# Both halves of expert 3's second layer as seven block products, with the second norm between their gates

**Profiler page.** How to read it: one execution, slowest core, us unless ns; L and a number is a source line. 1 busy time by engine, 2 the same in 40 slices (tenths; PEclk the granted TensorE clock), 3 DMA queues, 4 the chain that set the end, 5 groups by cost and what they waited for, 6 DMA issues and landing times.

```text
span 3873.8 us, 56599 instructions; the slowest of 8 cores (3854.2 to 3873.8 us)
## 1 busy us (share of the span) xinstructions
PE 3755.5 (97%) x18518; PEld 1720.5 (44%) x18518; DVE 1879.8 (49%) x3442; ACT 1488.8 (38%) x2457; POOL 317.6 (8%) x605
## 2 busy tenths in 40 slices
PE   6979999999999999999999999999999899999999
PEld 3534444444444444444444444444444344444444
DVE  1663545375355546454335545464326544434264
ACT  2343424243443244444442344435341352253413
POOL 1100000000000000000000000000000000000000
PEclk9989999999999999999999999999999999999999
DMA  9876866646776945345453645345443563453334
GB/s 183 159 179 128 245 154 197 156 147 154 157 165 142 287 144 153 135 118 135 115 117 112 219 154 137 140 116 155 110 107 96 193 188 110 120 139 100 106 85 158
DMA packets 136247, 572.83 MB, mean 148 GB/s; under 512 B 13337, under 2 KB 19869, under 8 KB 131614
## 3 DMA queue, kind: packets, MB, share of 16 engines
q0 software_dynamic: 86544, 408.47, 43.9%
q1 hardware_dynamic: 46592, 151.53, 10.6%
q10 hardware_dynamic: 2830, 9.23, 0.8%
HBM read 610.60 MB, written 120.06 MB: 189 GB/s over the span
## 4 chain that ended last, share of the span: by engine, by line
PE 88%; DMA 5%; DVE 3%; issue 2%; ACT 1%; SPq 0%; another core or an unknown queue 0%; ACTq 0%; DVEq 0%; POOL 0%; POOLq 0%
PE p L856 36%; PE p L802 23%; PE p L453 14%; PE p L1005 6%; PE p L594 3%; PE p L938 3%; PE p L464 1%; DMA stmp<-wmod 1%; PE p L540 1%; DMA ml_seven<-hA 1%; PE p L463 1%; DMA wring<-ml_seven 1%; DMA xz<-x_fm 1%; DMA x_sc<-xz 0%; PE p L573 0%
## 5 line engine op out<-in xcount | busy, mean ns | idle before, releaser
L802 PE MATMUL p<-u,wring 128*128 128x512 bf16 x4352 | 952.5, 379 | 1.5 <-ACT stmp L1350 1.5
L856 PE MATMUL p<-hbuf,wring 128*128 128x512 bf16 x3328 | 823.5, 380 | 23.1 <-DVE hbuf L1923 10.3
L802 PEld LDWEIGHTS p<-u,wring 128*128 128x128 bf16 x4352 | 425.6, 98 | 515.0 <-issue 1.9
L1242 ACT ACTIVATE p<-p 128x512 f32<-128x512 f32 x252 | 146.8, 583 | 968.3 <-DVE gtmp L1762 418.3
L856 PEld LDWEIGHTS p<-hbuf,wring 128*128 128x128 bf16 x3328 | 323.0, 98 | 414.5 <-issue 35.7
L856 PE MATMUL p<-modx,wring 128*128 128x512 bf16 x1664 | 429.4, 381 | 6.4 <-ACT p L1242 5.8
L1953 DVE TENSOR_TENSOR sT<-p,sT 128x512 f32<-128x512 f32 x144 | 99.6, 692 | 399.4 <-PE p L856 372.1
L1737 DVE SCALAR_TENSOR_TENSOR acc<-gtmp,dcols,acc 128x512 f32<-128x512 f32 x384 | 283.5, 743 | 0.0
L856 PEld LDWEIGHTS p<-modx,wring 128*128 128x128 bf16 x1664 | 161.2, 98 | 211.8 <-issue 25.0
L453 PE MATMUL p<-hbuf,wring 128*128 128x512 bf16 x1024 | 231.1, 383 | 2.9 <-DVE u L2150 1.4
L1005 PE MATMUL p<-u,wring 128*128 128x512 bf16 x1024 | 224.3, 379 | 0.0
(11 more groups left out here) (263 smaller groups left out, 4404.3 us busy)
## 6 DMA issues: line engine op xcount, KB each, us to landing
wring<-w_split POOLq DMA_DIRECT2D x96, 896.0 KB, 6.3
wring<-w POOLq DMA_DIRECT2D x96, 512.0 KB, 7.2
wring<-ml_split POOLq DMA_DIRECT2D x48, 896.0 KB, 5.3
wring<-m_split POOLq DMA_DIRECT2D x36, 896.0 KB, 5.8
wring<-ml POOLq DMA_DIRECT2D x56, 512.0 KB, 8.5
wring<-m_sc POOLq DMA_DIRECT2D x44, 512.0 KB, 5.8
wring<-f_split POOLq DMA_DIRECT2D x24, 896.0 KB, 5.6
wring<-c POOLq DMA_DIRECT2D x40, 512.0 KB, 7.0
```

Of the source, the lines that this page charges most:

```text
L802: m = t.matmul(p[:], w[:, k, :], u[:, k, half(n)], start=k == 0, stop=k == 15)
L856: m = t.matmul(p[:], w[:, k * 128:(k + 1) * 128], moving[:, k, :], start=start and k == 0, stop=k == 3, skip_group_check=True)
L1242: s.activation(out, P[bank_of[key + (bank,)]][:], AF.Copy).then_inc(S["act"], sig(key + (name,)))
```

**Starting point.**

| | before |
|---|---|
| median of 3 runs | 3889.4 us (3879.19 to 4508.69) |
| profiled execution, its own time | 3875.33 us |
| its span on the slowest core | 3873.8 us (all cores: 3854.2 to 3873.8) |
| TensorE matmuls busy | 3755.5 us, 97% |
| VectorE busy | 1879.8 us, 49% |
| ScalarE busy | 1488.8 us, 38% |
| mean granted TensorE clock, cores | 0.989 to 0.993 |

**Computes.**

```python
h = _layernorm(x, axis=-1) * (1 + ca) + sa
x = x + ga * attn(h)                     # linear attention scores in a band, layer norm
h = _layernorm(x, axis=-1) * (1 + cb) + sb
x = x + gb * ffn(h)

def ffn(x):                              # H = 1024, I = 4096, all four experts computed
    rw, sel = top_k(x @ router_w + ..., 2); rw = softmax(rw)
    e0 = silu(x @ sw_w1) * (x @ sw_w3) @ sw_w2
    e1 = gelu(sym @ me_c1w + me_c1b) @ me_c2w + me_c2b
    h2 = _layer_norm(h2 + ff, ce_n2g, ce_n2b)     # "n2", the second norm
    e2 = h2 @ ce_gen_w + ce_gen_b                 # "gen", expert 2's projection
    e3 = gelu(x @ ml_w1 + ml_b1) @ ml_w2 + ml_b2  # "ml1" and "ml2"
    return (rw[..., None] * gathered).sum(axis=2)
```

**Patch.** In quarters 1 to 3, half 0 of ml2 also goes by seven products. VectorE makes the sums of u for half 0 behind ml1's groups 5 to 7, and the second norm's eight chunks stand behind the gates of the four groups, as 1, 3, 2 and 2. ScalarE computes the norm's scale behind the copies of group 0. Quarter 0 stays plain, but makes and stores the block sums of half 0's weights too. A deferred P4 is issued after the first group of gen. In `second_group` the summed weights are waited for later. The two steps of the sums of h for the next quarter stand one group sooner, and the first copies of expert 0 and of ml1 half 1 have other waits.

```diff
@@ project (TensorE)
                             group(take("F", key, evac), lambda k: w[:, k, off:off + 128],
                                   lambda k: rhs[:, k, half(n)], key)
+                            finish_late()
@@ second_group (TensorE)
-                def second_group(g):
-                    key, j = (q, "ml2", 1, g), g
+                def second_group(part, g):
+                    key, j = (q, "ml2", part, g), 4 * part + g
                     plain, summed = (q, "ml2b", j), (q, "ml2t", j)
+                    ask(plain, summed)
                     weights(plain, 128)
-                    weights(summed, 128)
...
                         second()
+                    weights(summed, 128)
                     pv = claim(VBANK, key + ("v",))
...
-                    if g == 2 and q + 1 < NQ:
+                    if part and g == 2 and q + 1 < NQ:
                         logits(q + 1, "A")
@@ ffn (TensorE)
                 split_project("ml1", 0, 8, last_stat)
-                out_stage("ml2", 0, ("act", "ml1"))
+                if q:
+                    for g in range(4):
+                        second_group(0, g)
+                else:
+                    out_stage("ml2", 0, ("act", "ml1"))
                 t.wait_ge(S["dve"], C.at("dve", (q, "n2", "out", 7, 1)))
                 project("gen", 8, z, "dve", 0, nothing)
@@ ScalarE, first copies of expert 0
-                            free = ((q, "added", (q, "w2", 0, 7, 1)) if part else
-                                    (q - 1, "added", (q - 1, "ml2", 1, 7, 1)))
+                            free = (q, "gtmp", 0, 14) if part else (q - 1, "gtmp", 0, 94)
@@ ScalarE, behind ml1
-                    if q and part:
-                        for g in range(4):
...
-                    evac_waiting()
-                    if part == 0:
+                    def norm_logs():
                         for n in range(2):
                             log_of((q, "n2", n), n)
                             rstd_of((q, "n2", n), n)
+                    for g in range(4 if q else 0):
...
+                        holds((q, "ml2", part, g), held, ((first,), (second,)))
+                        if g == 0 and part == 0:
+                            norm_logs()
+                    evac_waiting()
@@ second_stage (VectorE)
                     for g in range(4):
-                        key = (q, "ml2", 1, g)
+                        key = (q, "ml2", part, g)
                         if g == 0:
-                            sum_u(3)
+                            sum_u(part, 3)
                         gate_late()
+                        if part and g >= 2 and q + 1 < NQ:
+                            sum_h(q + 1, g - 2)
...
                         done(key + ("C22",))
-                        gate((q, "ml2", 1, 2 * g, 1), 3, None, source=held(g % 2))
+                        gate((q, "ml2", part, 2 * g, 1), 3, None, source=held(g % 2))
                         late.append(g)
-                        if g >= 2 and q + 1 < NQ:
-                            sum_h(q + 1, g - 2)
+                        for i in () if part else ((0,), (1, 2, 3), (4, 5), (6, 7))[g]:
+                            normalise("n2", i, V_N2G, V_N2B)
+                    flush()
                     gate_late()
                     flush()
@@ out_normed (VectorE, quarter 0)
                         normalise(norm, fc, g, b)
...
+                        if nm == "ml2" and fc % 2:
+                            second_split(fc // 2)
                         for n in range(2):
                             gate((q, nm, 0, fc, n), e, bias)
@@ GpSimd, before a ring slot of quarter 0 is loaded again
-                    if q_old == 0 and nm_old == "ml2" and j_old >= 8:
-                        g.wait_ge(S["second"], 48 * ((j_old - 8) // 2 + 1))
+                    if q_old == 0 and nm_old == "ml2":
+                        g.wait_ge(S["second"], 48 * (j_old // 2 + 1))
@@ SyncE, quarter 0
                     store_split("ml1", 0, 8)
+                    for g in range(4):
+                        store_second(g)
```

More of the change, by code:

```diff
@@ L159, in build_nc @@
                 for nm, n in SPLIT.items()}
-    second_sc = nc.dram_tensor("ml2_seven", [4, 128, 14 * UNIT], BF16, kind="Internal").ap()
+    second_sc = nc.dram_tensor("ml2_seven", [8, 128, 14 * UNIT], BF16, kind="Internal").ap()
     h2_sc = nc.dram_tensor("h2_sc", [8, 128, 4096], BF16, kind="Internal").ap()
@@ L935, in seven @@
                             if sums is not None and g == 0 and k in (0, 6):
-                                t.wait_ge(S["dve"], C.at("dve", (q, "usum", sums, k and 3 or 2)))
+                                t.wait_ge(S["dve"], C.at("dve", (q, "usum", part, sums, k and 3 or 2)))
                             rhs = moving[:, k, :] if sums is None else usum(q, sums, k)
@@ L947, in second_group @@
                     pz = claim(bank, key + ("z",))
-                    frees[bank] = "dve", (q, "ml2", 1, 2 * g + 1, 1)
+                    frees[bank] = "dve", (q, "ml2", part, 2 * g + 1, 1)
                     user_of[key] = frees[WBANK]
-                    bank_of[key + ("w",)] = bank_of[q, "ml2", 1, 2 * g + 1, 0] = WBANK
-                    bank_of[q, "ml2", 1, 2 * g + 1, 1] = bank
-                    frees[WBANK] = "dve", (q, "ml2", 1, 2 * g + 1, 0)
+                    bank_of[key + ("w",)] = bank_of[q, "ml2", part, 2 * g + 1, 0] = WBANK
+                    bank_of[q, "ml2", part, 2 * g + 1, 1] = bank
+                    frees[WBANK] = "dve", (q, "ml2", part, 2 * g + 1, 0)
                     if g == 0:
-                        t.wait_ge(S["act"], C.at("act", (q, "ml1", 1, 7, 0)))
+                        t.wait_ge(S["act"], C.at("act", (q, "ml1", part, 7, 0)))
                     seven("P1", pz, plain, 2, low[:, :, half(0)], True)
@@ L957, in second_group @@
                         finish_late()
-                        t.wait_ge(S["act"], C.at("act", (q, "ml1", 1, 15, 0)))
+                        t.wait_ge(S["act"], C.at("act", (q, "ml1", part, 15, 0)))
                         second()
+                    weights(summed, 128)
                     pv = claim(VBANK, key + ("v",))
@@ L1026, in ffn @@
                 for g in range(4):
-                    second_group(g)
+                    second_group(1, g)
             for q in range(NQ):
@@ L1276, in split_evac @@
                     for g in range(groups):
-                        done = (("act", (q, nm, part, 2 * g - 4, 1)),) if g >= 2 else ()
-                        holds((q, nm, part, g), held,
-                              (done, (("act", (q, nm, part, 2 * g - 2, 0)),) if g else ()))
+                        first = (("act", (q, nm, part, 2 * g - 4, 1)),) if g >= 2 else ()
+                        second = (("act", (q, nm, part, 2 * g - 2, 0)),) if g else ()
+                        if q and (nm, part) == ("ml1", 1) and g < 2:
+                            first = (("dve", (q, "ml2", 0, 4 + 2 * g, 1)),)
+                            if g == 0:
+                                second = (("dve", (q, "ml2", 0, 6, 0)),)
+                        holds((q, nm, part, g), held, (first, second))
                         if g == 0 and stored is not None:
@@ L1335, in e0_seven @@
                         waiting.append(lambda g=g: second_half(g))
+                        free = ((q, "added", (q, "w2", 0, 7, 1)) if part else
+                                (q - 1, "added", (q - 1, "ml2", 1, 7, 1)))
                         holds((q, "w3", part, g), early_held,
-                              ((("dve", (q, "u", part, 2 * g - 2, 1)),) if g else (),
+                              ((("dve", (q, "u", part, 2 * g - 2, 1) if g else free),),
                                (("act", (q, "w1", part, 2 * g, 0)),)))
@@ L1404, in ffn @@
                             rstd_of((q, "n2", n), n)
+                    for g in range(4 if q else 0):
+                        first = (("dve", (q, "ml2", part, 2 * g - 4, 1)) if g >= 2 else
+                                 ("act", (q, "ml1", part, 12 + 2 * g, 1)))
+                        second = (("dve", (q, "ml2", part, 2 * g - 2, 0)) if g else
+                                  ("act", (q, "ml1", part, 14, 0)))
+                        holds((q, "ml2", part, g), held, ((first,), (second,)))
+                        if g == 0 and part == 0:
+                            norm_logs()
+                    evac_waiting()
+                    if q == 0 and part == 0:
+                        norm_logs()
             for q in range(NQ):
@@ L1776, in second_split @@
                 def second_split(g):
-                    keys = [(0, "ml2", 8 + 2 * g + f) for f in range(2)]
+                    keys = [(0, "ml2", 2 * g + f) for f in range(2)]
                     for key in keys:
@@ L1799, in second_split, with sum_u @@
                         S["dve"], sig(("second", g, T4)))
-                def sum_u(p):
+                def sum_u(part, p):
                     k = 2 * p
```

(60 more changed lines are left out.)

**After the run.** Run time went down by 0.59%.

The kernel after takes 3861.5 us, median of 6 runs, against 3885.3 us for the kernel before in the same comparison: ratio 0.9941, 95% interval 0.9924 to 0.9959. That is 0.6% or about 23 us less, and within 2%.

What follows compares the result with a forecast made beforehand. The prediction took TensorE to bound every stage touched, busy 97% of the span. Its terms, -21 - 13 + 19 + 3 + 4 = -8 us, from about 3884 us gave 3876 us, range 3856 to 3894, within 2% at 0.97.

Steps and rivals of the forecast that it cites:

- The 96 removed matmuls are worth 21 us: First half of quarters 1 to 3: 256 matmuls become 224, 96 fewer of 0.219 us each, 21.0 us less in all.
- gen will wait 6.4 us for the norm's last two chunks: Expert 2 projection, quarters 1 to 3: z ready 6.4 us after TensorE's last issue, 3 x 6.4 = 19 us added.
- P4, the group's last product, can't fill the wait: Expert 2 projection: the deferred product stands behind the projection's first group, so the 6.4 us wait stays unfilled.
- The boundary gives back 6.5 us twice, 13 us: Two quarter boundaries: sums of h one group earlier and a shorter copy wait give back 6.5 us each, 13 us.
- 3 us for heavier weight loads: New groups in quarters 1 to 3 read 7 units for each 4 before; 3 us added for waits.
- 4 us in quarter 0 for the second set of block sums: Quarter 0: VectorE forms four more sets of block sums whose stores hold up the ring and hA, 4 us added.
- The rival in which VectorE hides the norms: Norm ahead of the expert 2 projection: VectorE hides it and the kernel ends near 3857 us; no separate chance given.
- The strong case against: Quarter 0 stores and heavier loads starve the ring ahead of the projection, 25 us more, ending at 3900 us.

**Why the range held and the sum was 15 us too high.**

The main cause of the measured outcome: the gain comes from the quarter boundaries, not from the removed matmuls. The kernel before with only the sums of h one group sooner and the first copies' wait for an earlier gate took 3855.5 us, ratio 0.9939, and the whole change has 0.9941. The seven products in half 0 brought next to nothing, because the wait that they made for gen (expert 2's projection) ate more than they removed: the stage of ml2 half 0 and gen grew from 83.9 to 86.0 us in quarter 3, and fell to 78.3 us once the norm's chunks stood one group sooner.

Point by point. The prediction was 3876 us, 8 us under the kernel before; the measured times are 3861.5 and 3885.3 us. The figures below are of the slowest core's trace on either side, where nothing else is said.

1. *The 96 removed matmuls are worth 21 us.* They went (18518 to 18422 matmuls), and they are worth most of this where little waits: with the norm's chunks placed a group sooner, the stage of ml2 half 0 and gen fell from 83.9 to 78.3 us, 5.6 of the 7.0 us that 32 matmuls make. The rest is mostly a wait of 1.0 us for the last group's C22, the sum of VectorE that the late product P4 follows.

2. *gen will wait 6.4 us for the norm's last two chunks, three times, 19 us.* The mechanism was right, and it could be read off beforehand from program order: C22, its gate, and two chunks of about 2 us each stand one behind the other on VectorE. VectorE was through 6.4 us after the last product's end, as forecast, but the cost was larger. gen's first matmul came 0.5 us later still, which made the waits 6.8 to 7.0 us. And TensorE came back at a granted clock of 0.60, which cost 1.8 us more there and 1.4 to 2.6 us over all cores and quarters. So the stage went from 83.9 us to 86.5, 85.8 and 86.0 us in the three quarters, 6.5 us more in all. The prediction had the first two points at 2 us less in sum.

3. *P4, the group's last product, can't fill the wait, as it stands behind gen's first group.* Right for the kernel as changed. Issued ahead of gen's wait, P4 took 1.7 us off each stage, averaged over the cores and quarters of the traces.

4. *The boundary gives back 6.5 us twice, 13 us.* This step failed on size. The two boundaries fell from 17.1 and 18.3 us to 8.0 us each, 19.4 us together. The rows showed waits of 5.1 and 2.2 us and both went; left out was the low clock behind the first of them (granted 0.66 over the next 5 us, the first four matmuls took 1.5 us instead of 0.86). Averaged over the cores a boundary gave back 9.6 us, of which 6.8 are the sums of h and 2.8 the copy's wait: with only the sums put back, it took 14.8 us instead of 8.0 us, and the kernel 3876.2 us, ratio 0.9992.

5. *3 us for heavier weight loads.* Wrong in sign. The stage reads 7 units for each 4, and yet the waits for `ml_seven` weights went from 0.8 to 4.2 us a core to nothing on seven of eight. They stayed in the kernel with the boundary changed alone, 1.0 to 4.9 us. The change also moved the wait for the summed weights behind the first product; whether that or the other order of loads did it was not tried.

6. *4 us in quarter 0 for the second set of block sums.* No row stood behind this term, and nothing of it shows. ml2's first stage there is 56.1 us before and after, and from gen's start to the first shared step of quarter 1 it is 146.6 us before and 145.9 us after.

The range held partly by luck: the errors had both signs. Points 4 to 6 came out 6, 7 and 5 us better than forecast, points 1 and 2 together 8.5 us worse. The low clock was left out on both sides, behind gen's waits (5.8 us in three quarters, against the change) and behind the boundaries' waits (4.7 us in two, for it).

The stretches of the two traces add up. From quarter 0's second layer to the end the kernel after needs 20.9 us less: 19.4 at the two boundaries, 5.0 in half 1 of the second layer (of which 4.0 were waits for weights), 0.7 from quarter 0 to 1, 1.0 in the stages between and 1.2 behind the last groups, against 6.5 more in half 0 and gen (each part is rounded). The core of the trace after came to quarter 0's second layer 3.0 us later than that of the trace before, so the spans differ by 17.9 us. The 5.0 us in half 1 are why the whole change ends level with the boundary edit alone, in spite of the 6.5 us: the first is mostly the vanished waits of point 5, the second is point 2.

The rival in which VectorE hides the norms at the group boundary was not what the kernel did, but it is what it could do. With the chunks behind the gates of the four groups as 2, 3, 3 and 0 the kernel took 3839.5 us, ratio 0.9904 (0.9882 to 0.9925). The strong case against, starved weights ahead of gen, did not show in any trace.

**What to carry to other kernels.**

When a stage gets fewer matmuls, look at what its last step hands to the next one: the work that used to be spread over 16 even gates now comes in four lumps, and whatever stands behind the last lump is on the critical path. Put work that a next stage waits for behind an early lump, and work that nobody waits for behind the last one; here this order alone was worth 14 us by the ratios and 21 us by the profiled spans, about as much as the arithmetic that was meant to be saved. Price an idle stretch with the slow matmuls behind it, when it is added and when it is removed: behind the waits of 6.8 to 7.0 us they cost 1.4 to 2.6 us here. And where a diff has a small second part, cost it with the same care as the first: here it was the whole gain.

**What the runs showed of the hardware.**

The low clock mostly followed shorter gaps too. With P4 ahead of the wait, TensorE was idle for 1.1 us and then 3.8 us, and in the stage shown gen still began at a mean granted clock of 0.58 in its first 4 us, where 6.95 us at one go gave 0.60. After both, the next stretch was back at 1.00:

```profile
3718.00:3722.00 4.00, 3.73 (x11) 1.41 (x12) 1.99 (x4) 0.00 (x0) 0.00 (x0) 0.58 0.25 106
3722.00:3727.00 5.00, 4.95 (x24) 2.29 (x24) 3.50 (x5) 0.00 (x0) 0.00 (x0) 1.00 0.00 0
```

In 22 of the 24 such stages (8 cores, quarters 1 to 3) gen took 29.2 to 30.6 us, where at full clock it takes 27.8 us. In the other two, on cores 2 and 5 in quarter 2, the same two gaps left the granted clock at 1.00, and gen took 27.8 us. With one wait of 6.8 to 7.0 us, none of 24 stages escaped. So splitting the wait brought back the time of the product put into it, and the clock only now and then.
